# ScalarE writes the causal mask into the scores' bank, and the steps of a pass stand in another order

### What is the reference?

```python
q = _dequant_matmul(hidden_states, qw_q, scales_q).reshape(b, s, NH, HD).transpose(0, 2, 1, 3)
k = _dequant_matmul(hidden_states, qw_k, scales_k).reshape(b, s, NKV, HD).transpose(0, 2, 1, 3)
v = _dequant_matmul(hidden_states, qw_v, scales_v).reshape(b, s, NKV, HD).transpose(0, 2, 1, 3)
q = _apply_rope(q, cos, sin)
k = _apply_rope(k, cos, sin)
k = jnp.repeat(k, rep, axis=1)
v = jnp.repeat(v, rep, axis=1)
scores = jnp.einsum('bhqd,bhkd->bhqk', q, k) / math.sqrt(HD)
causal = jnp.tril(jnp.ones((s, s), dtype=bool))
scores = jnp.where(causal[None, None], scores, jnp.finfo(scores.dtype).min)
attn = jax.nn.softmax(scores.astype(jnp.float32), axis=-1).astype(q.dtype)
ctx = jnp.einsum('bhqk,bhkd->bhqd', attn, v)
ctx = ctx.transpose(0, 2, 1, 3).reshape(b, s, NH * HD)
return _dequant_matmul(ctx, qw_o, scales_o)
```

### What was edited?

For all but the first two score blocks, the matmul of the mask goes. Instead ScalarE copies the mask, repeated for four heads, into the scores' bank as soon as the exponentials of the block two before have been read out of it (`seed_mask`), and the score matmuls add onto what stands there. The steps of a pass stand in another order on TensorE, ScalarE, VectorE and GpSimd, the list of products that assigns the banks is changed with them, and the wait for the bank of transposes is now derived from a list of turns.

```diff
--- before.py
+++ after.py
@@ -52,8 +52,9 @@
 
 
 PRODUCTS = (
-    "G0 G1 G2 G3 G4 O0 G5 O1 G6 G7 O2 G8 O3 G9 G10 O4 G11 O5 G12 O6 G13 G14 O7 G15 O8 G16 G17 O9 G18 O10 G19 "
-    "G20 O11 G21 O12 G22 O13 G23 O14 O15").split()
+    "G0 G1 G2 G3 G4 G5 O0 G6 G7 G8 O1 G9 G10 G11 O2 O3 G12 O4 O5 O6 G13 O7 G14 G15 G16 O8 O9 G17 O10 G18 G19 "
+    "G20 O11 O12 G21 G22 G23 O13 O14 O15").split()
+TURNS = "V T0 T1 T2 T3".split()
 
 
 def wait(eng, sem, value):
@@ -137,6 +138,8 @@
         def y_of(half, nt):
 
             return y[:, half * BPH:(half + 1) * BPH, nt * P:(nt + 1) * P]
+
+        mask = consts[:, 1, :]
 
         def cos_of(c):
 
@@ -260,6 +263,7 @@
         rotated = sem("rotated")
         v_turned = sem("v_turned")
         v_ready = sem("v_ready")
+        mask_seeded = sem("mask_seeded")
         scored = sem("scored")
         max_done = sem("max_done")
         exp_done = sem("exp_done")
@@ -366,6 +370,20 @@
                 return (product_ps[3], pv_ps)[u % 2]
             return product_bank(f"O{u}")
 
+        def wait_turn_bank(f, name):
+
+            at, body = TURNS.index(name) - 1, f
+            while body >= -1:
+                if at < 0:
+                    at, body = at + len(TURNS), body - 1
+                if TURNS[at] == "V" and -1 <= body < LAST:
+                    wait(nc.tensor, v_ready, body + 2)
+                    return
+                if TURNS[at] != "V" and body >= 0:
+                    wait(nc.tensor, probs_t_ready, BPH * body + int(TURNS[at][1:]) + 1)
+                    return
+                at -= 1
+
         def wait_product_bank(f, name):
 
             at, body = PRODUCTS.index(name) - 4, f
@@ -402,8 +420,10 @@
             if c == RING + 1:
                 wait(eng, v_turned, p + 1)
             elif c >= RING:
+                wait(eng, cos_done, rope_index(p, c - RING) + 1)
                 wait(eng, sin_done, rope_index(p, c - RING) + 1)
             elif p > 0:
+                wait(eng, cos_done, rope_index(p - 1, c + RING) + 1)
                 wait(eng, sin_done, rope_index(p - 1, c + RING) + 1)
 
 
@@ -560,35 +580,36 @@
                         wait(pool, group_done, GROUPS * (f + 1) + KC * (c + 1))
                         convert(c)
 
-                def outs(u):
+                def outs(*products):
                     if f > 0:
-                        add_part(f - 1, u)
+                        for u in products:
+                            add_part(f - 1, u)
 
                 cosine(0)
+                weights(0)
                 sine(0)
-                weights(0)
+                outs(3)
                 total(0)
+                sine(2)
+                cosine(2)
+                total(2)
+                cosine(3)
+                outs(7)
                 weights(1)
-                outs(3)
-                weights(2)
-                cosine(2)
-                sine(2)
-                weights(3)
-                total(2)
-                outs(7)
-                cosine(3)
                 sine(3)
-                weights(4)
                 total(3)
                 cosine(4)
+                weights(2)
+                weights(3)
+                sine(4)
+                cosine(5)
+                total(4)
+                sine(5)
+                total(5)
                 outs(11)
-                sine(4)
+                weights(4)
+                outs(15)
                 weights(5)
-                total(4)
-                cosine(5)
-                sine(5)
-                outs(15)
-                total(5)
 
             for c in range(NT):
                 wait(pool, w_first_in[c], 16)
@@ -658,6 +679,13 @@
                                                 accum_out=row_sum[:, s, h:h + 1])
                 last.then_inc(exp_done, 1)
 
+            def seed_mask(n):
+
+                s = n % 2
+                wait(act, exp_done, n - 1)
+                nc.scalar.activation(score_ps[s].rearrange("p (h k) -> p h k", k=P),
+                                     mask.unsqueeze(1).broadcast_to([P, QPK, P]), ACT.Copy).then_inc(mask_seeded, 1)
+
             def normalise(n):
 
                 s = n % 2
@@ -715,6 +743,10 @@
                     if f >= 0:
                         exps(n + s)
 
+                def seed(s):
+                    if f >= 0 and n + s < NB * NKV:
+                        seed_mask(n + s)
+
                 def norm(s):
                     if f >= 0:
                         normalise(n + s)
@@ -742,31 +774,35 @@
                 scale_groups(0)
                 scale_groups(1)
                 scale_groups(2)
-                outs(3)
-                weights(0)
                 exp(0)
                 exp(1)
+                seed(2)
                 norm(0)
+                outs(3)
+                scale_groups(3)
+                copy_values()
+                seed(3)
                 norm(1)
-                copy_values()
-                scale_groups(3)
                 copy_turned(0)
                 exp(2)
-                exp(3)
+                weights(0)
+                outs(7)
                 copy_head(0)
-                outs(7)
+                scale_groups(4)
                 copy_turned(1)
                 norm(2)
-                scale_groups(4)
+                exp(3)
                 copy_head(1)
-                norm(3)
                 copy_turned(2)
                 scale_groups(5)
+                outs(11)
+                norm(3)
+                copy_head(2)
+                seed(4)
+                copy_turned(3)
                 weights(1)
-                outs(11)
-                copy_head(2)
-                copy_turned(3)
                 weights(2)
+                seed(5)
                 copy_head(3)
                 outs(15)
                 weights(3)
@@ -961,42 +997,37 @@
                         cut_heads(n + s)
 
                 add_groups(0, 1, 2, 3)
+                add_groups(1, 1, 2)
                 outs(0)
-                add_groups(1, 1)
+                maximum(0)
+                add_groups(1, 3)
+                maximum(1)
                 outs(1)
-                add_groups(1, 2)
-                outs(2)
-                add_groups(1, 3)
-                maximum(0)
-                maximum(1)
                 add_groups(2, 1)
                 inv(0)
-                add_groups(2, 2)
+                add_groups(2, 2, 3)
                 inv(1)
+                outs(2, 4, 5, 6)
                 maximum(2)
+                add_groups(3, 1, 2)
                 maximum(3)
-                outs(4)
-                add_groups(2, 3)
-                outs(5, 6)
-                add_groups(3, 1)
                 inv(2)
-                add_groups(3, 2)
-                inv(3)
                 add_groups(3, 3)
                 cut(0)
-                outs(8, 9)
+                outs(8)
                 add_groups(4, 1)
-                cut(1)
+                outs(9)
                 add_groups(4, 2)
                 outs(10)
                 add_groups(4, 3)
+                inv(3)
+                cut(1)
+                outs(12)
+                add_groups(5, 1, 2)
                 cut(2)
-                add_groups(5, 1)
-                outs(12)
-                add_groups(5, 2)
-                cut(3)
                 add_groups(5, 3)
                 outs(13, 14)
+                cut(3)
 
             phase(-1)
             cut_x(1)
@@ -1224,31 +1255,29 @@
             def scores(n):
 
                 b, s = n % NB, n % 2
-                wait(pe, exp_done, n - 1)
+                wait(pe, mask_seeded, n - 1)
                 if n % BPH == 0:
                     wait(pe, rotated, RT * (n // BPH + 1))
-                nc.tensor.matmul(score_ps[s][:, :], ident_b[:, :], mask_b[:, :, :].rearrange("p h k -> p (h k)"),
-                                 start=True, stop=False)
+                if n < 2:
+                    nc.tensor.matmul(score_ps[s][:, :], ident_b[:, :], mask_b[:, :, :].rearrange("p h k -> p (h k)"),
+                                     start=True, stop=False)
                 for h in range(QPK):
                     mm = nc.tensor.matmul(score_ps[s][:, h * P:(h + 1) * P], q_t[:, h, b * P:(b + 1) * P],
-                                          k_t[:, b * P:(b + 1) * P], start=False, stop=(h == QPK - 1))
+                                          k_t[:, b * P:(b + 1) * P], start=False, stop=(n >= 2 or h == QPK - 1),
+                                          skip_group_check=(n >= 2))
                 mm.then_inc(scored, 1)
 
             def turn_probs(n):
                 s, p = n % 2, n // BPH
                 wait(pe, probs_ready, n + 1)
-                wait(pe, probs_t_ready, n)
-                if n % BPH == 0:
-                    wait(pe, v_ready, min(p + 2, 2 * NKV))
+                wait_turn_bank(p, f"T{n % BPH}")
                 for h in range(QPK):
```

(61 more changed lines are left out.)

### What does the profiler show before the change?

The page is one execution under the profiler, slowest core; times in us unless marked ns, Lnnn a source line. Parts: engine busy times, 40 slices in busy tenths (PEclk is TensorE's granted clock), DMA queues, the critical chain, the costliest instruction groups (busy, mean ns, idle before and its releaser), DMA issues. The chain is left out here.

```text
span 768.3 us, 11016 instructions
## 1 busy us (share of the span) xinstructions
PE 685.3 (89%) x3344; PEld 449.9 (59%) x3360; DVE 558.1 (73%) x864; ACT 430.5 (56%) x1190; POOL 432.2 (56%) x379
## 2 busy tenths in 40 slices
PE   4588999999999999999999999996899889968994
PEld 2365766767667676676766767655455443336651
DVE  5757788887888888888888888883343139999455
ACT  2256958659577595775957759576323534612100
POOL 3849688697877968869778796682120000002102
PEclk9889999999999999999999999999999999999997
DMA  8435632341251333234125122122010000020002
GB/s 285 124 85 138 192 114 55 97 124 31 80 140 40 74 111 78 56 96 124 37 75 149 32 67 66 45 73 93 1 55 1 1 1 1 0 86 2 1 0 109
DMA packets 29468, 56.45 MB, mean 73 GB/s; under 512 B 4705, under 2 KB 4961, under 8 KB 28898
## 3 DMA queue, kind: packets, MB, share of 16 engines
q1 hardware_dynamic: 29410, 55.76, 25.4%
HBM read 32.67 MB, written 2.10 MB: 45 GB/s over the span
## 5 line engine op out<-in xcount | busy, mean ns | idle before, releaser
L907 DVE SCALAR_TENSOR_TENSOR arena<-ps,arena 128x512 f32<-128x512 f32 x288 | 214.6, 745 | 42.8 <-ACT arena L647 23.7
L1219 PE MATMUL ps<-x_hi,w_sb 128*128 128x512 f32 x384 | 177.4, 462 | 36.8 <-DVE x_lo L889 17.5
L935 DVE SCALAR_TENSOR_TENSOR y<-ps,arena,y 128x512 f32<-128x512 f32 x192 | 140.7, 743 | 20.2 <-PE ps L1280 17.9
L1219 PE MATMUL ps<-x_lo,w_sb 128*128 128x512 f32 x384 | 154.0, 401 | 0.0
L647 ACT ACTIVATE arena<-ps,arena 128x512 f32<-128x512 f32 x96 | 67.1, 699 | 111.2 <-PE ps L1219 100.8
L514 POOL TENSOR_TENSOR arena<-arena,consts 128x512 f32<-128x512 f32 x80 | 104.3, 1303 | 41.0 <-DVE arena L907 41.0
L520 POOL TENSOR_TENSOR arena<-arena,consts 128x512 f32<-128x512 f32 x80 | 103.5, 1293 | 41.9 <-DMA arena<-arena 41.5
L1219 PEld LDWEIGHTS ps<-x_hi,w_sb 128*128 128x128 f32 x384 | 73.9, 192 | 83.2 <-issue 36.7
L1280 PE MATMUL ps<-heads_hi,wo_sb 128*128 128x512 f32 x256 | 119.1, 465 | 3.7 <-DVE y L935 1.5
L530 POOL TENSOR_TENSOR arena<-arena 128x512 f32<-128x512 f32 x80 | 103.2, 1290 | 7.3
L538 POOL TENSOR_TENSOR y<-arena,y 128x512 f32<-128x512 f32 x64 | 82.1, 1283 | 42.7 <-ACT arena L690 42.2
(11 more groups left out here) (116 smaller groups left out, 946.2 us busy)
## 6 DMA issues: line engine op xcount, KB each, us to landing
arena<-arena SPq DMA_DIRECT2D x160, 128.0 KB, 2.3
arena<-in_qkv SPq DMA_DIRECT2D x48, 256.0 KB, 4.0
arena<-in_o SPq DMA_DIRECT2D x32, 256.0 KB, 3.9
arena<-in_x_t SPq DMA_DIRECT2D x8, 256.0 KB, 5.3
y<-in_x SPq DMA_DIRECT2D x4, 512.0 KB, 4.2
arena<-in_ctx_t SPq DMA_DIRECT2D x4, 512.0 KB, 5.7
out<-y SPq DMA_DIRECT2D x8, 256.0 KB, 2.2
arena<-in_wk SPq DMA_DIRECT2D x1, 1024.0 KB, 5.1
```

The source lines that it names most:

```text
L907: nc.vector.scalar_tensor_tensor(acc, product_bank(f"G{KC * c + g}"), scale_of(p // 2, c, g), acc, ALU.mult, ALU.add).then_inc(dve_scaled, 1)
L935: nc.vector.scalar_tensor_tensor(dst, by_tile(out_bank(p, u)), out_scale_of(p // 2, u), dst, ALU.mult, ALU.add).then_inc(out_added, 1)
L1219: mm = nc.tensor.matmul(product_bank(f"G{u}"), w_sb[:, c, g, :], part[:, g, half * HALF:(half + 1) * HALF], start=(k == 0), stop=(k == 1))
```

### What were the times without the change?

| what | before |
| --- | --- |
| time, median of 3 runs | 769.2 us (769.02 to 770.24) |
| the profiled execution | 770.07 us, span 768.3 us |
| TensorE matmul busy | 685.3 us (89%) |
| VectorE busy | 558.1 us (73%) |
| ScalarE busy | 430.5 us (56%) |
| GpSimd busy | 432.2 us (56%) |
| mean granted clock | 0.984 |

### What happened to the run time?

The kernel now needs 5.2% less time.

The changed kernel takes 730.3 us (728.3 to 731.3, 4 runs) against 769.1 us (767.85 to 770.24, 4 runs) for the kernel before: ratio 0.9484, 95% interval 0.9468 to 0.9500. That is 39 us off, three times the 13 us forecast, and outside the range of 743 to 767.

A forecast was written before the change was run, and what follows sets the result against it. TensorE was taken as the limit, busy 33.75 of 35 us in the attention passes. Removing 62 mask matmuls saves 13.0 us, with new and removed waits about cancelling: 769.2 - 13 = 756 us, range 743 to 767.

The forecast's parts named there:

- TensorE waits little between its matmuls: In the attention passes: TensorE busy 33.75 of 35 us, its one returning wait 12.1 us in 13 passes.
- the waits taken and given would cancel: In each pass: a remaining wait of 0 to 1 us, about what the shortened wait at the pass's start gives back.
- The mask matmuls' worth: On TensorE in the attention passes: 62 mask matmuls removed at 0.21 us each, 13.0 us saved.
- ScalarE has the room for the copies: On ScalarE: 62 copies at about 0.6 to 0.69 us, some 2.6 us a pass, fit in its idle time.
- two score blocks, a turn and eight products: Ahead of the third score block: about 5.4 us of work with seven products, just covering the copy's 5.2 us.
- The rotation as the danger: At a pass's first score block: TensorE may wait for GpSimd's last rotation, expected wait remaining 0 to 1 us.
- the nine products ahead of the block: From a pass's start to its first score block: nine products instead of thirteen, about 4.1 us at 0.46 us each.
- The wait of 2.2 us in every pass: At the first score block if the rotation stays late: 33 us lost in 15 passes, time 789 us; slower: 0.09.

### Why was the prediction wrong?

The main cause of the 39 us is the new order of steps, which the prediction had counted as worth nothing: with the mask matmuls left in, the new order alone took the kernel from 770.0 to 740.8 us. The copies of the mask in place of the matmuls took it from there to 730.3.

1. **That TensorE waits little between its matmuls: this step failed.** It was read off the busy time (33.75 of 35 us) and off one listed wait of 12.1 us. But a 512-column matmul is listed with 0.39 us while the next one starts after 0.23 us, so that waits of up to 0.16 us vanish in busy time. Counted by starts, a pass before needs 80 matmuls of products at 0.23 us (18.4), four score blocks of 0.81 and four masks of 0.22 us (4.1), five turns of 0.36 (1.8) and four weighings of about 0.9 (3.6), together 28 us; it lasted 31.9. Some 4 us of waits stood in each of 15 passes, not the 1 us listed. The new order took 1.8 us of them (a pass of 30.1 us with the mask matmuls left in); in the changed kernel, which needs some 27 us without the mask matmuls and takes 29.2, some 2 us are still there. That busy time hides such waits fits what the Trainium skill says in "Perfetto Trace Analysis", section "Identifying the Most-Contended Engine": "matmul busy % (`TensorMatrix` occupancy) is not a good measure of how close you are to roofline"; it names weight-load busy time as one of two measures to use instead. The trace agrees: between the two kernels matmul busy time in a 35 us stretch went from 33.75 to 34.23 us, weight loading from 23.79 to 25.93, by 9.0%, while passes went through faster by 9.2% (31.9 / 29.2).

2. **That the waits taken and given would cancel: wrong, by the order's 29 us.** The prediction set a rotation wait of 0 to 1 us against the first product's wait. Measured by starts, the first product's wait of 1.09 us went to zero, while the first score block's wait for the rotation came to 0.2 us a pass on average with the new order alone (0.3 in the changed kernel), and the waits of 0.35 us at the fourth score block and of 0.5 us before two products late in the pass, G17 and O11, went too. Together these are some 1.7 of the 1.8 us by which a pass of the new order alone was shorter; smaller changes both ways make up the rest. Two of these waits in the kernel before, at the fourth score block and at G17:

```profile
335.36 1.05 PE L1233 MATMUL ps<-arena 128*128 128x128 f32 x8
336.53 0.39 PE L1230 MATMUL ps<-mask_b,ident_b 128*128 128x512 bf16 x1
336.75 1.05 PE L1233 MATMUL ps<-arena 128*128 128x128 f32 x8
337.56 0.47 PE L1280 MATMUL ps<-heads_hi,wo_sb 128*128 128x512 f32 x1
...
344.40 0.39 PE L1219 MATMUL ps<-x_lo,w_sb 128*128 128x512 f32 x1
344.78 0.50 PE L1219 MATMUL ps<-x_hi,w_sb 128*128 128x512 f32 x1
345.12 0.40 PE L1219 MATMUL ps<-x_lo,w_sb 128*128 128x512 f32 x1
```

   The fourth block needs 0.81 us (336.75 to 337.56); from the third to the mask of the fourth it is 1.17. G17 starts 0.38 us behind the matmul before it and holds TensorE 0.34, where 0.23 is usual; the profile lists neither as idle time.

3. **Why the first product waited.** Products go round four banks, so a pass's first product needs the bank of the product four back. The end of one pass of the kernel before, VectorE and then TensorE (L926 is the subtraction of the heads, L907 the read of a group, L935 the read of an output product; L1280 writes output products, L1219 the projection):

```profile
319.52 0.69 DVE L926 TENSOR_TENSOR heads_lo<-ps,heads_hi 128x512 fp32r<-128x512 f32 x1 [1.08 <-ACT heads_hi L682]
...
322.12 0.69 DVE L926 TENSOR_TENSOR heads_lo<-ps,heads_hi 128x512 fp32r<-128x512 f32 x1
322.73 0.74 DVE L907 SCALAR_TENSOR_TENSOR arena<-ps,arena 128x512 f32<-128x512 f32 x1
323.39 1.40 DVE L935 SCALAR_TENSOR_TENSOR y<-ps,arena,y 128x512 f32<-128x512 f32 x2
```

```profile
321.52 0.39 PE L1280 MATMUL ps<-heads_lo,wo_sb 128*128 128x512 f32 x1
...
322.90 0.39 PE L1280 MATMUL ps<-heads_lo,wo_sb 128*128 128x512 f32 x1
324.27 0.47 PE L1219 MATMUL ps<-x_hi,w_sb 128*128 128x512 f32 x1 [0.98 <-DVE y L935]
```

   The bank is O13's. O13 was written by 321.91, but VectorE had idled 1.08 us for ScalarE's copy of the heads, then had a subtraction of the heads and group G23 standing ahead, and reached O13 at 323.39. In the changed kernel (L962, L943 and L971; L1309, L1250, and L1291 for the weighing):

```profile
329.38 0.74 DVE L943 SCALAR_TENSOR_TENSOR arena<-ps,arena 128x512 f32<-128x512 f32 x1
330.04 1.40 DVE L971 SCALAR_TENSOR_TENSOR y<-ps,arena,y 128x512 f32<-128x512 f32 x2
331.45 0.69 DVE L962 TENSOR_TENSOR heads_lo<-ps,heads_hi 128x512 fp32r<-128x512 f32 x1
```

```profile
329.76 1.02 PE L1291 MATMUL ps<-arena 128*128 128x512 f32 x2
330.21 0.80 PE L1309 MATMUL ps<-heads_hi,wo_sb 128*128 128x512 f32 x1
330.85 0.40 PE L1309 MATMUL ps<-heads_lo,wo_sb 128*128 128x512 f32 x1
331.08 0.40 PE L1250 MATMUL ps<-x_hi,w_sb 128*128 128x512 f32 x1
```

   G23 is now the product four back, VectorE reads it first (329.38 to 330.12), and the weighing of the values gives TensorE 0.9 us of work in between: the bank is free 1 us before it is wanted. Putting only VectorE's three last steps of the old kernel into TensorE's order, with nothing else changed, took 770.0 to 759.0 us, so that this wait by itself is worth 11 of the order's 29 us. Filling the wait between the third and the fourth score block with a product as well gave 755.1. The remaining 14 us of the order are only read from traces: the waits before G17 and O11 add up to 0.5 us in a pass of the kernel before (the longer matmul behind each wait counted in) and to nothing in the new order. No run took these apart, nor the parts of the four engines in them.

4. **The mask matmuls' worth: nearly right, but only in the new order.** Forecast 13.0 us (62 x 0.21); with the order in place it was 10.4 (740.8 to 730.3). By starts, a score block got shorter by 0.23 us, four times a pass, and the wait for the rotation longer by some 0.1 us: in thirteen later passes that made 0.83 us each, 10.8 in all. The first two passes together gained nothing (57.8 us with the mask matmuls, 57.9 with the copies); why stays open.

5. **That ScalarE has the room for the copies: true by its busy share, false in the old order.** With the copies put into the old order, everything else left, the kernel took 805.3 us against 770.0. The third and fourth score blocks there already stood close behind the exponentials that empty their banks; with a copy in between they waited 0.69 and 0.90 us in a pass, and ScalarE came a further 1.0 us late for another product. The changed kernel puts two score blocks, a turn and eight products (the prediction counted seven) ahead of the third block, and its copy is done in time: 5.6 us behind the start of the first block (342.88, from 337.28), where 5.2 was forecast, with the third block at 6.0 (343.29), where 5.4 was. That part of the prediction held.

6. **The rotation as the danger: the size was right, in part by luck.** Forecast was a wait of 0 to 1 us of the first score block for it; measured were 0.3 on average, all of it from three of thirteen steady passes (1.9, 1.1 and 0.6 us). The addition that stood ahead of the last rotation was moved behind it, and in the other ten passes the rotation ended 4.7 to 5.3 us after the pass's first product, where the kernel before had 6.0 to 7.1. The luck is in the nine products ahead of the block: the prediction put them at 4.1 us, and they took 5.1 or 5.7, because some of them stood waiting for their own banks. Had they taken 4.1 us, the block would by these ends have waited 0.6 us or more in every pass. The wait of 2.2 us in every pass that the prediction named as its danger did not come.

### What carries over to other kernels?

Where TensorE looks 96% busy, add up what its instructions need from start to start and hold that against the period of the loop: the difference, here 4 of 32 us, is the most that an order of steps can win (this one won 1.8), and it is not in the busy time. An engine that empties several banks should read them in the order in which they are written, and steps whose result is wanted later should stand behind the read of a bank that is wanted next; here three lines of VectorE's order were worth 11 us. The Trainium skill ("Perfetto Trace Analysis", section "Optimizing Tensor Performance") has independent matmul groups rotate through banks so that emptying one overlaps the next; at a pass's first product four rotating banks did not do that here, with a wait of 1.09 us, until the reads stood in the right order. Work moved to an engine with idle time is only free if it lies outside the chain that the limiting engine waits for: the same copies cost 35 us in one order and brought 10 in the other.

### What did the runs show of the hardware that was not expected?

With the copies alone in the old order, TensorE's granted clock fell to half (1.2 of 2.4 GHz) in the middle of two of the steady passes, right after the two waits for the copies. The busy time by engine of that kernel there, the clock in the column behind GpSimd's:

```profile
core 0: us, PE busy (x) PEld busy (x) DVE busy (x) ACT busy (x) POOL busy (x), PEclk, DMA share, GB/s
...
322.00:324.00 2.00, 1.16 (x8) 0.97 (x8) 0.79 (x3) 1.97 (x10) 1.39 (x2) 1.00 0.00 0
...
325.00:326.00 1.00, 1.00 (x6) 1.00 (x6) 0.00 (x0) 1.00 (x4) 0.00 (x0) 0.50 0.00 0
```

Those two passes took 35.5 us instead of 33.8; the other steady passes had the same waits and kept the full clock. Of the four executions of that kernel the two with a mean granted clock of 0.978 took 802.3 and 803.0 us, those with 0.974 and 0.972 took 807.6 and 808.3, so that some 5 of the 35 us come and go with the clock. In the kernel before and in the changed kernel the steady passes ran at full clock throughout.
